# First attention's scores with a restacked contraction, and a reordered prologue

**Profile.** One profiled execution on the slowest core, in us unless ns is written; L12 is line 12 of the kernel. 1 busy time (PEld: TensorE's weight loads), 2 busy tenths in 40 slices (PEclk: granted clock), 3 DMA queues, 4 the chain that ended last, 5 costly groups with the idle time before them and its releaser, 6 DMA issues.

```text
span 1228.6 us, 16201 instructions
## 1 busy us (share of the span) xinstructions
PE 1139.6 (93%) x5354; PEld 852.6 (69%) x5354; DVE 884.9 (72%) x1540; ACT 680.1 (55%) x834; POOL 287.2 (23%) x191
## 2 busy tenths in 40 slices
PE   4899999999999999999999999999998699868867
PEld 3576777777777777777777777777676577645546
DVE  5677777766677777776666777777774678877878
ACT  3355555556655555555665555555555344455655
POOL 6322221322211111111122111111111200056531
PEclk9899999999999999999999999999999799978888
DMA  6000000000000000000000000000000000000001
GB/s 168 20 20 20 3 9 0 0 0 0 0 0 0 0 0 0 0 0 0 0 0 0 0 0 0 0 0 1 1 1 1 1 1 1 1 1 1 1 0 35
DMA packets 9109, 8.73 MB, mean 7 GB/s; under 512 B 3026, under 2 KB 7828, under 8 KB 8980
## 3 DMA queue, kind: packets, MB, share of 16 engines
q1 hardware_dynamic: 4756, 6.40, 1.7%
q10 hardware_dynamic: 4320, 1.90, 0.6%
HBM read 7.25 MB, written 1.05 MB: 7 GB/s over the span
## 4 chain that ended last, share of the span: by engine, by line
PE 80%; DVE 12%; issue 3%; ACT 2%; POOL 1%; DMA 1%; DVEq 0%; ACTq 0%
PE ps L1092 21%; PE ps L1094 21%; PE ps L1093 21%; PE ps L1125 9%; PE ps L1247 2%; DVE max_part L821 2%; DVE gmax L993 1%; DVE x_centred L779 1%; DVE gsum L1000 1%; DMA x_tok<-in_x_dram 1%; DVE p_lo L836 1%; PE ps L1099 1%; DVE tile_stats L760 1%; PE ps L1301 1%; PE ps L1131 1%
## 5 line engine op out<-in xcount | busy, mean ns | idle before, releaser
L549 ACT ACTIVATE p_hi<-ps 128x1024 fp32r<-128x1024 f32 x256 | 262.9, 1027 | 365.4 <-PE ps L1094 365.3
L821 DVE TENSOR_REDUCE max_part<-ps 128x1 f32<-128x512 f32 x512 | 336.6, 684 | 82.1 <-PE ps L1125 81.7
L438 POOL TENSOR_TENSOR p_lo<-p_full,p_hi 128x1024 fp32r<-128x1024 f32 x64 | 151.7, 2392 | 689.4 <-ACT p_full L555 689.4
L555 ACT ACTIVATE p_full<-ps 128x1024 f32<-128x1024 f32 x256 | 260.8, 1019 | 0.0
L836 DVE TENSOR_TENSOR p_lo<-p_full,p_hi 128x1024 fp32r<-128x1024 f32 x192 | 241.3, 1257 | 8.5 <-ACT p_full L555 7.5
L1125 PE MATMUL ps<-ctxT_hi,q_hi 96*128 96x512 f32 x512 | 204.7, 410 | 6.1 <-DVE max_part L821 5.1
L1092 PE MATMUL ps<-p_hi,ctx_hi 128*97 128x512 f32 x512 | 204.6, 400 | 2.5 <-DVE p_lo L836 1.3
L1092 PE MATMUL ps<-q_hi,ctxT_hi 100*128 100x512 f32 x512 | 205.9, 402 | 0.5 <-ACT p_full L555 0.5
L1094 PE MATMUL ps<-q_hi,ctxT_lo 100*128 100x512 f32 x512 | 202.9, 396 | 0.0
L1094 PE MATMUL ps<-p_hi,ctx_lo 128*97 128x512 f32 x512 | 202.3, 395 | 0.0
L1093 PE MATMUL ps<-q_lo,ctxT_hi 100*128 100x512 f32 x512 | 202.1, 395 | 0.0
(11 more groups left out here) (243 smaller groups left out, 1265.3 us busy)
## 6 DMA issues: line engine op xcount, KB each, us to landing
weight_stage<-in_w_dram SPq DMA_DIRECT2D x3, 576.0 KB, 3.6
x_tok<-in_x_dram ACTq DMA_DIRECT2D x4, 256.0 KB, 12.4
out_dram<-x_tok SPq DMA_DIRECT2D x4, 256.0 KB, 2.3
ctxT<-in_ctxT_dram SPq DMA_DIRECT2D x1, 768.0 KB, 8.6
ctx_k<-in_ctx_dram ACTq DMA_DIRECT2D x1, 768.0 KB, 10.9
wq0T<-in_wq_dram SPq DMA_DIRECT2D x1, 512.0 KB, 3.9
wo<-in_wo_dram SPq DMA_DIRECT2D x1, 512.0 KB, 10.3
wk0T<-in_wk_dram SPq DMA_DIRECT2D x1, 384.0 KB, 5.3
```

The costliest lines, as they stand in the source:

```text
L438: pool.tensor_tensor(p_lo[:, j % 4, :], p_f[:, j % 2, :], f32(p_hi[:, j % 4, :]), ALU.subtract).then_inc(pl_pool_done, 1)
L549: nc.scalar.activation(p_hi[:, j % 4, :], src, ACT.Exp, scale=SCORE0).then_inc(ph_done, 1)
L555: nc.scalar.activation(p_f[:, j % 2, :], src, ACT.Exp, scale=SCORE0).then_inc(pf_done, 1)
L821: nc.vector.reduce_max(mx_part[:, k // NC, k % NC:k % NC + 1], ps[:, max_bank(k, first), :], axis=AX).then_inc(mx_read, 1)
```

**Timings so far.**

| what | value |
|---|---|
| time, median of 3 runs | 1229.21 us (1228.36 to 1230.46) |
| the profiled execution's own time | 1230.38 us |
| its span in the trace | 1228.6 us |
| TensorE busy | 1139.6 us, 93%, 5354 matmuls |
| VectorE busy | 884.9 us, 72% |
| ScalarE busy | 680.1 us, 55% |
| GpSimd busy | 287.2 us, 23% |
| chain that ended last | TensorE 80%, VectorE 12% |
| exponential, rounded (L549) | 256 times, mean 1027 ns |
| exponential, full (L555) | 256 times, mean 1019 ns |
| maximum of 512 scores (L821) | 512 times, mean 684 ns |
| low half of a pair, VectorE (L836) | 192 times, mean 1257 ns |
| low half of a pair, GpSimd (L438) | 64 times, mean 2392 ns |
| granted TensorE clock | mean 0.967 of full speed |

**Task.**

```python
qh = _split_heads(jnp.einsum('bnq,qi->bni', x, Wq))
kh = _split_heads(jnp.einsum('bmc,ci->bmi', context, Wk))
vh = _split_heads(jnp.einsum('bmc,ci->bmi', context, Wv))
sim = jnp.einsum('hid,hjd->hij', qh, kh) * SCALE
mean = jnp.mean(sim, axis=-1, keepdims=True)
sim = (sim - mean) * ATTN_MATRIX_SCALE + mean
attn = jax.nn.softmax(sim, axis=-1)
out = jnp.einsum('hij,hjd->hid', attn, vh)
...
return jnp.einsum('bni,iq->bnq', out, Wout) + bout
...
x = x + _L0_xattn_ref(_layernorm(x, axis=-1), ctx_768, ...)
```

**Patch.** The split score product is stacked anew. Of the 288 contraction rows of the three passes (96 high x high, 96 low x high, 96 high x low), 128 stand in one full pass (`k_a`, `q_a`), 128 in a second (`k_b`, `q_b`), and the remaining 32 stand with the 4 rows of the maximum in a third of 36 rows (`k_c`, `q_c`). The third operands exist twice, at partitions 0 to 35 and 64 to 99, and the two key tiles of a pair use one copy each, into different banks. Scores of two pairs are now made together, at even steps, so that four 36-row matmuls stand next to each other. ScalarE makes four copies of a projected query instead of one, VectorE two subtractions instead of one and two products for the maximum's row instead of one. The maxima are spread 4, 2, 4, 2, 3, 1 over the steps instead of 3, 3, 3, 3, 3, 1.

The prologue makes head 0's A alone first and the other heads' between the first maxima. The transposed context is loaded after the first chunk of x and rounded in four chunks. Chunks 2 and 3 of the first normalisation, the weight sums, the masks and the selection constants move into head 0's blocks, which are written out of the loop; the output bias enters through head 0's product matrix and not through an addition to x.

```diff
-        MX_SLOTS = (3, 3, 3, 3, 3, 1)
+        MX_SLOTS = (4, 2, 4, 2, 3, 1)
...
@@ ScalarE
             def q_high(i, n):
-                act.wait_ge(proj_done, n + 1)
-                copy(q_hi[0:C, i % 2, :], ps[0:C, Q_BANK, :]).then_inc(qh_done, 1)
+                q_first(i, n)
+                q_other(i)
+            def q_first(i, n):
+                act.wait_ge(proj_done, n + 1)
+                copy(q_a[0:C, i % 2, :], ps[0:C, Q_BANK, :]).then_inc(qh_done, 1)
+            def q_other(i):
+                copy(q_b[C3:2 * C3, i % 2, :], ps[0:C3, Q_BANK, :])
+                copy(q_c[0:C2, i % 2, :], ps[C3:C, Q_BANK, :])
+                copy(q_c[C3:C3 + C2, i % 2, :], ps[C3:C, Q_BANK, :]).then_inc(q_rest, 1)
...
@@ VectorE
-            def q_low(i, n):
-                dve.wait_ge(qh_done, n + 1)
-                nc.vector.tensor_tensor(q_lo[0:C, i % 2, :], ps[0:C, Q_BANK, :], f32(q_hi[0:C, i % 2, :]),
+            def q_low(i, n, first=False):
+                dve.wait_ge(*((qh_done, 1) if first else (q_rest, n + 1)))
+                nc.vector.tensor_tensor(q_b[0:C3, i % 2, :], ps[0:C3, Q_BANK, :], f32(q_a[0:C3, i % 2, :]), ALU.subtract)
+                nc.vector.tensor_tensor(q_a[C:P, i % 2, :], ps[C3:C, Q_BANK, :], f32(q_a[C3:C, i % 2, :]),
                                         ALU.subtract).then_inc(ql_done, 1)
...
-                nc.vector.tensor_tensor(q_hi[C:C + TC, i % 2, :], ps[0:TC, Q_BANK, :], tile_mask[:],
+                nc.vector.tensor_tensor(q_c[C2:C2 + TC, i % 2, :], ps[0:TC, Q_BANK, :], tile_mask[:], ALU.mult)
+                nc.vector.tensor_tensor(q_c[C3 + C2:C3 + C2 + TC, i % 2, :], ps[0:TC, Q_BANK, :], tile_mask[:],
                                         ALU.mult).then_inc(mrow_done, 1)
...
@@ TensorE
-            def scores(i, j):
+            def two_full(i, j, e, start):
+                o = ps[:, S_BANK + 2 * (j % 2) + e, :]
+                mm(o, key_tile(k_a, j, e), q_a[:, i % 2, :], start=start, stop=False)
+                return mm(o, key_tile(k_b, j, e), q_b[:, i % 2, :], start=False, stop=not start)
+            def rest_pair(i, j, start):
                 for e in range(2):
-                    kt = 2 * j + e
-                    o = ps[:, S_BANK + 2 * (j % 2) + e, :]
-                    keys = slice(kt * P, (kt + 1) * P)
-                    last = mm3(o, ctxT_hi[:, keys], ctxT_lo[:, keys], q_hi[:, i % 2, :], q_lo[:, i % 2, :])
-                    if e:
-                        last.then_inc(s_done, 1)
-                    yield
+                    rows = slice(e * C3, e * C3 + C2 + TC)
+                    last = mm(ps[:, S_BANK + 2 * (j % 2) + e, :], key_tile(k_c[rows, :], j, e), q_c[rows, i % 2, :],
+                              start=start, stop=not start)
+                return last
+            def scores(i, j, second_free=None, rows_done=None):
+                two_full(i, j, 0, True)
+                yield
+                two_full(i, j, 1, True)
+                if rows_done is not None:
+                    pe.wait_ge(mrow_done, rows_done)
+                rest_pair(i, j, False).then_inc(s_done, 1)
+                if second_free is not None:
+                    pe.wait_ge(pf_done, second_free)
+                rest_pair(i, j + 1, True)
+                two_full(i, j + 1, 0, False)
+                yield
+                two_full(i, j + 1, 1, False).then_inc(s_done, 1)
+                yield
...
@@ TensorE, body of a block
-                        if s < PAIRS - 2:
+                        if ahead and s < PAIRS - 2:
                             pe.wait_ge(pf_done, g + 1)
-                            scores_part()
-                            scores_part()
+                            sc = scores(qb, s + 2, second_free=g + 2)
+                            next(sc)
+                            if s:
+                                one_max()
+                            next(sc)
+                            one_max()
+                            next(sc)
...
-                        if s >= PAIRS - 2 and more:
-                            pe.wait_ge(mrow_done, i + 2)
-                            scores_part()
-                            scores_part()
+                        if ahead and s == PAIRS - 2:
+                            pe.wait_ge(pf_done, g + 1)
+                            for _ in scores(qb + 1, 0, second_free=g + 2, rows_done=i + 2):
+                                pass
...
@@ TensorE, prologue
-            for h in range(H0):
-                last = mm(ps[:, A_BANK + h // 4, (h % 4) * C:(h % 4 + 1) * C], wq0[:, h, :], wk0[:, h, :], start=True, stop=True)
...
-            ln_turn(1)
+            mm(ps[:, Q_BANK, 0:C], wq0[:, 0, :], wk0[:, 0, :], start=True, stop=True).then_inc(A0_done, 1)
+            ln_turn(1, 0)
```

More of the change, by code:

```diff
@@ L206, in two_layer_xattn_ffn @@
         ld_x = [sem(f"loaded_x_chunk{n}") for n in range(NC)]
-        ld_bout, ld_ctx, ld_w0, ld_b0, ld_l1, ld_stage = sems("loaded", "bout ctx qk0 vo0 l1 stage")
+        ld_bout, ld_ctxT, ld_ctx, ld_w0, ld_b0, ld_l1, ld_stage = sems("loaded", "bout ctxT ctx qk0 vo0 l1 stage")
         stored = sem("stored")
@@ L285, in f32 @@
             return ap.bitcast(F32)
+        turned1 = turned_x[:]
+        A_full = A_whole[:]
+        C3 = 2 * P // 4
+        C2 = C - C3
         def bank4(b):
@@ L310, in two_layer_xattn_ffn, with ln_bank @@
         LN_BANK = {1: 0, 2: 0, 3: 4, 4: 0}
+        def ln_bank(k, n):
+            return Q_BANK if k == 1 and n >= 2 else LN_BANK[k] + n
         @block.sync
@@ L369, in _ @@
                                pattern=[[-1, W]], channel_multiplier=P).then_inc(c_ident, 1)
[L370 to L390, removed]
             def current_head(h, after):
-                if after is not None:
-                    pool.wait_ge(proj_done, after)
+                pool.wait_ge(proj_done, after)
                 pool.tensor_copy(Acur[:, 0, :], A_hi[:, bass.ds(h, 1), :].rearrange("p a c -> p (a c)"))
@@ L439, in p_low, with pool_body @@
                                    ALU.subtract).then_inc(pl_pool_done, 1)
-            def pool_body(h, weights=None, last=False):
+            def pool_body(h, weights=None, first=False, last=False):
                 for qb in range(NC):
@@ L444, in pool_body @@
                         p_low(h * NC + qb, j)
+                    if first and qb < 2:
+                        inverse_root(1, qb + 2)
                     if last and qb:
@@ L453, in split_some, with constants_and_first_weights @@
                 return lambda: [split_weights(k) for k in ks]
-            pool_body(0, weights=[split_some((0,)), split_some((1,)), split_some((2,)), split_some((3,))])
+            def constants_and_first_weights():
+                later_constants()
+                split_weights(0)
+            pool_body(0, weights=[constants_and_first_weights, split_some((1,)), split_some((2,)), split_some((3,))], first=True)
             pool_body(1, weights=[split_some((4, 5)), split_some((6,)), lambda: ternary_weights(0), lambda: ternary_weights(1)])
@@ L514, in first_std, with ln_high @@
                 nc.scalar.activation(row_std[:, i], row_var[:, i], ACT.Sqrt).then_inc(ln_std, 1)
[L516 to L519, removed]
+            def ln_high(k, n):
+                act.wait_ge(ln_T, NC * (k - 1) + n + 1)
+                copy(chunk(xT_hi, n), ps[:, ln_bank(k, n), :]).then_inc(ln_hi, 1)
             for n in range(NC):
@@ L530, in _ @@
[L530 to L535, removed]
-            def q_high(i, n):
-                act.wait_ge(proj_done, n + 1)
-                copy(q_hi[0:C, i % 2, :], ps[0:C, Q_BANK, :]).then_inc(qh_done, 1)
+            act.wait_ge(A0_done, 1)
@@ new lines, in _ @@
+            copy(Acur[:, 0, :], ps[:, Q_BANK, 0:C]).then_inc(A0_hi_done, 1)
+            ln_high(1, 0)
+            first_std(1)
+            def q_first(i, n):
[5 more added lines that the diff above has]
+                copy(q_c[C3:C3 + C2, i % 2, :], ps[C3:C, Q_BANK, :]).then_inc(q_rest, 1)
@@ L542, in exps, with keys_copy @@
+            def q_high(i, n):
+                q_first(i, n)
+                q_other(i)
+            def keys_copy(n):
+                act.wait_ge(keys_lo, 2 * n + 1)
+                copy(chunk(k_c[C3:C3 + C2, :], n), f32(chunk(k_c[0:C2, :], n))).then_inc(keys_copied, 1)
             def exps(i, j, first=False):
@@ L559, in o_copy, with act_body @@
                 copy(o_sb[:], ps[0:C + 1, O_BANK, :]).then_inc(o_copied, 1)
-            q_high(0, 0)
+            q_first(0, 0)
+            act.wait_ge(ld_ctxT, 16)
+            for n in range(NC):
+                copy(chunk(k_a[0:C, :], n), chunk(ctxT[0:C, :], n)).then_inc(ctxT_hi_done, 1)
+            act.wait_ge(ln_T, 2)
+            copy(chunk(xT_hi, 1), ps[:, ln_bank(1, 1), :])
+            copy(turned1, ps[:, ln_bank(1, 1), :]).then_inc(ln_hi, 1)
+            act.wait_ge(ql_done, 1)
+            q_other(0)
+            copy(k_a[C:P, :], ctxT[C3:C, :]).then_inc(keys_hi, 1)
```

(132 more changed lines are left out.)

219 lines of the change are left out of this document (134 added, 85 removed).

**Forecast.** TensorE was taken to set the pace, busy all 28.00 us of a 28 us stretch. A loop gain of some 27 to 35 us and some 15 us from the prologue led to 1182 us, range 1155 to 1211.

**Effect.** The edit cost 7.0% of the run time.

The changed kernel takes 1314.88 us (median of 4 runs, 1312.33 to 1318.74) against 1229.84 us in the runs beside it: ratio 1.0696, 95% interval 1.0673 to 1.0720, so it is slower by about 85 us. The profiled span is 1313.8 us against 1228.6.

What follows compares the result with a forecast made beforehand.

Steps and rivals of the forecast that it cites:

- Row halves run together: Attention loop, TensorE: a key tile needs two passes plus half a shared slot; 1.87 us a block, 60 us over 32 blocks.
- A switch in and out: Attention loop: entering and leaving the half-height form costs 0.08 us, twice in each of four groups; 0.6 us a block, 20 us.
- Scores that wait for the second probability pair: Attention loop: ScalarE's output copy and three exponentials delay scores, about 0.4 us a block, 13 us in all.
- no further stall: Attention loop: VectorE's two more operations a block, some 1.3 us, and four maxima in one step add no stall.
- VectorE's added operations hide in its idle time: Attention loop: VectorE, busy 19.72 of 28 us, takes two more operations a block, some 1.3 us, without a stall.
- The prologue returns 15 us: Prologue: maxima start near 14 us instead of 28.36, first values about 33 instead of 49.21; some 15 us gained.
- a little would come back in head 0: Head 0's blocks: a little of the prologue's some 15 us gain is lost again there; no size given.
- 60 - 20 - 13: Attention loop: 60 us of slots removed, less 20 us for switches and 13 us for waiting scores.

**Why the prediction was wrong.**

The main cause of the measured 85 us is the new order of TensorE's work, scores of two pairs at once in every second step with the maxima spread to fit: with the old order put back alone the kernel took 1275.5 us instead of 1314.9, and with the third pass at full height in both kernels the same step is 1254.9 against 1318.3. The second cause is one added subtraction on VectorE: without it alone the kernel took 1288.5 us. The cost of each part is best read as a ladder of block times, one part of the change added at each step, from the traces of kernels that differ in that part alone (first to last output copy, divided by 31):

| kernel | us a block | step | time, us |
|---|---|---|---|
| before the change | 28.20 | | 1229 |
| restacked operands and new prologue; old order, full height, one subtraction | 28.53 | +0.33 | 1237.0 |
| with the second subtraction on VectorE | 29.09 | +0.56 | 1254.9 |
| with the new order | 30.94 | +1.85 | 1318.3 |
| with the third pass at half height: the changed kernel | 30.79 | -0.15 | 1314.9 |

From the 9th to the 25th output copy, where all blocks are alike, the five kernels take 28.05, 28.32, 28.87, 30.87 and 30.62 us a block: the same ladder, with 0.26 for the last step. The new order is worth 1.85 of the 2.59 us. With the half-height form on both sides, putting the order back gave 1.03 us (30.79 to 29.76; 1314.9 to 1275.5 us), and that in spite of four more entries into the form. What a step is worth depends on what stands below it: in the old order with the half-height form TensorE was busy all of 400 to 522 us, and with full passes in their place it waited 0.9 us there for maxima, which suggests that the switches into and out of the half-height form had hidden part of VectorE's extra work. The steps are therefore not prices that add up in any order.

- **Row halves run together, so 8 of 116 slots a block go, 1.87 us.** Right, mechanism and size. With both tiles in one half the kernel took 1369.2 us against 1314.9. The Trainium skill, "TensorEngine Tiling (Array Packing)", Key Properties, says that different tiles can load weights and multiply in parallel; the traces agree, with four 36-row matmuls in 0.67 us where one half alone needs 1.12.
- **A switch in and out costs 2 x 0.08 us, taken from the pitch after the 4-column matmul.** Too small by more than half. A group costs 0.40 us beyond its shared slots, 1.6 us a block against the 0.6 forecast. The same section says that a change of tiling mode drains TensorE; these traces show its price here. It leaves 1.87 - 1.6 = 0.27 us of gain a block by the pitches; the block times give 0.15, and 0.26 where all blocks are alike. The third pass at full height took 1318.3 us, the same as the changed kernel within the runs.
- **Scores that wait for the second probability pair cost 0.4 us a block, and nothing else stalls.** This is the step that turned the sign. The wait itself was as foreseen (a group of 1.28 instead of 0.87 us once a block, 0.41 more). But "no further stall" was wrong. Per block TensorE also loses 0.46 us before the 4-column matmul and 0.92 after it, because VectorE gets the last maximum too late and does the low half of pair 6 after it, and 0.34 before the output projection, for the copy on ScalarE. With the 0.41 and the 0.65 of the next point these make 2.8 us, less the gain of 0.27 about 2.5, against 2.57 measured where all blocks are alike. That the late last maximum makes the two waits at the end of a block is read from the timelines; no run moved that maximum alone. The forecast added up busy time (VectorE 19.72 of 28 us) and did not follow VectorE's own order through the end of a block.
- **VectorE's added operations hide in its idle time.** Wrong. One of them alone is worth 26 us in the changed kernel (1314.9 to 1288.5), though VectorE is busy only 71% of the span. It stands between two maxima, and TensorE has but two banks for maxima, so 0.65 us of it falls straight on TensorE in step 4. The other operation that was to hide, the second product, and four maxima in one step were not tested alone.
- **The prologue returns 15 us.** Mis-sized: the first maximum comes at 16.7 us instead of 28.4, but the first values at 43.8 instead of 49.2, a gain of 5 and not 15. Scores wait until 30.3 us for ScalarE, whose queue holds copies and a table load; the clock granted between 30 and 40 us is 0.66, so passes there take 0.43 us; and the second pair waits 2.5 us for an exponential that stands behind four query copies. In the first block the rest is lost, and its output copy comes 4.7 us later than before: there TensorE stands idle 3.43 us for the normalisation of a chunk of x that was moved into this block, and the clock granted from 60 to 67 us is then 0.50, where the kernel before has 1.00. The forecast had said that a little would come back in head 0; about 10 us did, in its first block alone. With the old order the first output copy came at 69.2 us, 4 us earlier than before, so the new order takes this gain too.

The sum said 1182 us. It had the loop gain 27 to 35 us (its terms, 60 - 20 - 13, give 27; nothing was named for the 35) and it lost 80; the prologue and the first block were to give about 15 and cost 5.

**What to carry to other kernels.**

Before work on a full engine is regrouped, follow the other engines' program order through the tightest hand-off of a period: spare busy time does not help an operation that stands between two buffers which the full engine is waiting for. Splitting one operation by partitions doubled its time here, since each part (0.67 and 0.69 us) cost as much as the whole (0.68). And a half-height pass is only worth as much as the full passes that it saves, less the way in and out: a group of four gained 0.06 us here (0.87 against 0.93), a group of two lost 0.15 (0.61 against 0.465). Setup that is moved out of a prologue is not free either: where TensorE has to stop for it, as for 3.43 us in the first block, the granted clock can fall too, as it did here to 0.50 for 7 us.

**What the runs showed of the hardware that had not been expected.**

- Entering and leaving the half-height form costs 0.38 to 0.40 us at full clock, the same for a group of two (0.61 us in all) and of four (0.87), and shows as pitches of 0.32 to 0.34 us around the group and a longer group, not as one gap. With the full-height pass in the same place there is none of it.
- Four 36-row matmuls in one row half took 1.12 us, against 0.67 in both halves. The second to the fourth start 0.23 us apart, like full passes, so without a partner in the other half the half-height form saves nothing, and its way in and out (1.31 us for the group against 0.93) is still paid.
- VectorE's subtraction of 512 columns took 0.67, 0.69 and 0.68 us at 64, 32 and 96 partitions.
